# The end of a recurrent kernel: residual, statistics and normalisation of the last pair

## The diff under test

In the tail alone. `x1_rows` is multiplied by the identity into PSUM, and `h_all` (as weights) times the identity is accumulated on it, so that PSUM holds the residual; for chain 1 the batches are spread over two banks, one read by ScalarE in the end and one by VectorE. The statistics and the normalisation read PSUM, and `res2` is no longer written. VectorE, not GpSimd, adds EPS and forms `-mean * rstd`; GpSimd keeps the power. Of chain 1, VectorE normalises 2 batches of the first half and 3 of the second; ScalarE does the rest.

```diff
+            def tail_batches(c, half):
+                on_act = GB if c == 0 else (2, 1)[half]
+                return range(on_act), range(on_act, GB)
+            def tail_bank(c, half, on_dve):
+                return psum[:, BANK[c][((GATE_F, GATE_I), (GATE_G, GATE_O))[on_dve][half]], :]
...
+                def rows_and_residual(c, i, half):
+                    if half == 0:
+                        pe.wait_ge(gate_ready[c], i * n_gates)
+                        pe.wait_ge(res2_ready[c], (i - 1) * 2)
+                    for on_dve, batches in enumerate(tail_batches(c, half)):
+                        if batches:
+                            of = slice(batches[0] * D, (batches[-1] + 1) * D)
+                            nc.tensor.matmul(tail_bank(c, half, on_dve)[:, of], ident[:],
+                                             x1_rows[:, (n_pairs - 1) * 2 * UW + c * UW + half * GW:][:, of],
+                                             start=True, stop=False)
+                    if half == 0:
+                        pe.wait_ge(h_ready[c], i * n_slots)
+                    for on_dve, batches in enumerate(tail_batches(c, half)):
+                        for b in batches:
+                            mm = nc.tensor.matmul(tail_bank(c, half, on_dve)[:, b * D:(b + 1) * D],
+                                                  h_all[c][:, :, half * GB + b], ident[:],
+                                                  start=False, stop=(b == batches[-1]))
+                    mm.then_inc(rows_mm[c], 1)
                 def tail(i):
                     for c in range(2):
-                        rows(c, i, 0, GATE_F)
-                        rows(c, i, 1, GATE_I)
+                        for half in range(2):
+                            rows_and_residual(c, i, half)
...
# ScalarE: out_sb from tail_bank(c, half, False) for tail_batches(c, half)[0], after tail_shift >= n + 1
...
# VectorE
+                def tail_statistics(c, i, half):
+                    dve.wait_ge(rows_mm[c], i * 2 - 1 + half)
+                    ...  bn_stats of each batch from tail_bank(...)
+                def variances(c, i, half):
+                    ...
+                    nc.vector.tensor_scalar(unit_veps[c][:, at], unit_moments[c][:, at, 1], EPS, None,
+                                            ALU.add).then_inc(tail_veps, 1)
+                def shifts(c, i, half):
+                    dve.wait_ge(rstd2_ready[c], i + half)
+                    nc.vector.scalar_tensor_tensor(unit_nmr[c][:, at], unit_moments[c][:, at, 0], -1.0,
+                                                   unit_rstd[c][:, at], ALU.mult, ALU.mult).then_inc(tail_shift, 1)
...
                 def tail(i):
                     halves = [(c, half) for c in range(2) for half in range(2)]
-                    for n in range(len(halves) + 2):
+                    for n in range(len(halves) + 1):
                         if n < len(halves):
                             c, half = halves[n]
-                            residual(c, i, half, (GATE_F, GATE_I)[half])
+                            tail_statistics(c, i, half)
+                        if n > 0:
+                            c, half = halves[n - 1]
+                            moments(c, i * 2 - 1 + half, range(half * GB, (half + 1) * GB))
+                            variances(c, i, half)
                         if n > 1:
                             c, half = halves[n - 2]
-                            moments(c, i * 2 - 1 + half, range(half * GB, (half + 1) * GB))
-                        if 1 <= n <= len(halves):
-                            last_c, last_half = halves[n - 1]
-                            statistics(last_c, i, last_half)
+                            shifts(c, i, half)
                     dve.wait_ge(out_sent[1], 16 * (n_pairs - 1))
-                    dve.wait_ge(shift2_ready[1], i + 1)
-                    for b in (UB - 2, UB - 1):
...
+                    dve.wait_ge(tail_shift, 3)
+                    normalized(0)
+                    shifts(1, i, 1)
+                    dve.wait_ge(tail_shift, 4)
+                    normalized(1)
...
# GpSimd: one power for each half, after tail_veps >= n + 1
```

More of the change, by code:

```diff
@@ L861, in adjacent_residual_kernel @@
             out_sb = s2("out_sb", [D, 2, GW])
-            last_out_ready = sem("last_out_ready")
+            last_out_ready, tail_veps, tail_shift = sem("last_out_ready"), sem("tail_veps"), sem("tail_shift")
             prod_ready, cell_ready, tanh_ready, h_ready, hi_ready, split_ready = (
@@ L1136, in tail @@
                 def tail(i):
[L1137 to L1141, removed]
+                    for n, (c, half) in enumerate(((0, 0), (0, 1), (1, 0), (1, 1))):
+                        act.wait_ge(tail_shift, n + 1)
+                        for b in tail_batches(c, half)[0]:
+                            at, of = slice(b * D, (b + 1) * D), half * GB + b
+                            ins = nc.scalar.activation(out_sb[c][:, half, at], tail_bank(c, half, False)[:, at], ACT.Identity,
+                                                       bias=unit_nmr[c][:, of:of + 1], scale=unit_rstd[c][:, of:of + 1])
+                        ins.then_inc(out_ready[c], 1)
                 pairs(act, body, tail)
@@ L1188, in body @@
                             dve.wait_ge(out_ready[c], i)
+                def tail_statistics(c, i, half):
+                    dve.wait_ge(rows_mm[c], i * 2 - 1 + half)
+                    for on_dve, batches in enumerate(tail_batches(c, half)):
+                        for b in batches:
+                            ins = nc.vector.bn_stats(unit_stats[c][:, half * GB + b, :],
+                                                     tail_bank(c, half, on_dve)[:, b * D:(b + 1) * D])
+                    ins.then_inc(stats2_ready[c], 1)
@@ new lines, in variances @@
+                def variances(c, i, half):
+                    at = slice(half * GB, (half + 1) * GB)
+                    dve.wait_ge(moments2_ready[c], i + half)
+                    nc.vector.tensor_scalar(unit_veps[c][:, at], unit_moments[c][:, at, 1], EPS, None,
+                                            ALU.add).then_inc(tail_veps, 1)
+                def shifts(c, i, half):
+                    at = slice(half * GB, (half + 1) * GB)
+                    dve.wait_ge(rstd2_ready[c], i + half)
+                    nc.vector.scalar_tensor_tensor(unit_nmr[c][:, at], unit_moments[c][:, at, 0], -1.0,
+                                                   unit_rstd[c][:, at], ALU.mult, ALU.mult).then_inc(tail_shift, 1)
@@ new lines, in normalized @@
+                def normalized(half):
+                    for b in tail_batches(1, half)[1]:
+                        at, of = slice(b * D, (b + 1) * D), half * GB + b
+                        ins = nc.vector.tensor_scalar(out_sb[1][:, half, at], tail_bank(1, half, True)[:, at],
+                                                      unit_rstd[1][:, of:of + 1], unit_nmr[1][:, of:of + 1],
+                                                      ALU.mult, ALU.add)
+                    ins.then_inc(last_out_ready, 1)
@@ L1243, in phase2_gpsimd @@
                         pool.wait_ge(out_ready[c], i)
-                for c in range(2):
-                    for half in range(2):
-                        scales(c, slice(half * GB, (half + 1) * GB), n_pairs + half)
+                for n, (c, half) in enumerate(((0, 0), (0, 1), (1, 0), (1, 1))):
+                    at = slice(half * GB, (half + 1) * GB)
+                    pool.wait_ge(tail_veps, n + 1)
+                    nc.gpsimd.tensor_tensor(unit_rstd[c][:, at], unit_veps[c][:, at], minus_half[:, at],
+                                            ALU.pow).then_inc(rstd2_ready[c], 1)
             def phase2_sync(sp):
@@ L1257, in phase2_sync @@
                         sp.wait_ge(out_ready[c], n_pairs + half)
-                        if (c, half) == (1, 1):
-                            sp.wait_ge(last_out_ready, 1)
+                        if c == 1:
+                            sp.wait_ge(last_out_ready, half + 1)
                         sp.dma_start(out[:, pair_cols(n_pairs - 1, c, half)], out_sb[c][:, half]).then_inc(out_sent[c], 16)
```

## What the kernel has to compute

```python
def _layernorm(x, axis=-1, eps=1e-05):
    m = jnp.mean(x, axis=axis, keepdims=True)
    v = jnp.var(x, axis=axis, keepdims=True)
    return (x - m) / jnp.sqrt(v + eps)
...
    x = _layernorm(x + _L0_gnn_ref(x, L0_gnn_W, adj), axis=-1)          # masked attention
    x = _layernorm(x + _L1_gnn_ref(x, adj, Wg0, bg0, Wg1, bg1, Wih, Whh, bih, bhh), axis=-1)
...
# in _L1_gnn_ref: h is replaced by LSTMs over windows of p = 1, 2, 3, 4 tokens, one after the other
    for p in range(1, MAX_SKIP + 1):
        nw = Tv // p
        wins = h[:, :nw * p, :].reshape(Bv * nw, p, Hd)
        last = _lstm_last(Wih[p - 1], Whh[p - 1], bih[p - 1], bhh[p - 1], wins)
        h = h.at[:, jnp.arange(nw) * p + (p - 1), :].set(last.reshape(Bv, nw, Hd))
```

## The kernel as it stood

| | |
|---|---|
| device time, median of 3 | 509.74 us (509.14 to 509.75) |
| profiled execution: its own time, its span | 510.42 us, 508.5 us |
| mean granted TensorE clock, share of full | 0.977 |
| busy share: TensorE, VectorE, ScalarE, GpSimd | 90%, 82%, 74%, 24% |

### One profiled run, no edit

One profiled execution on the slowest core, in us unless ns is written; L12 is line 12 of the kernel. 1 busy time (PEld: TensorE's weight loads), 2 busy tenths in 40 slices (PEclk: granted clock), 3 DMA queues, 4 the chain that ended last, 5 costly groups with the idle time before them and its releaser, 6 DMA issues.

```text
span 508.5 us, 10858 instructions
## 1 busy us (share of the span) xinstructions
PE 458.2 (90%) x3629; PEld 381.4 (75%) x3644; DVE 416.4 (82%) x1015; ACT 374.3 (74%) x764; POOL 122.6 (24%) x171
## 2 busy tenths in 40 slices
PE   6788999999999979979989999899999899999881
PEld 3566788887878766657989588887779895889870
DVE  3889999999999987467777899777998577997675
ACT  1466788888888897766667867788766888666874
POOL 2755454444544322110000204000204002021004
PEclk9899999999999999999999999999999899999895
DMA  5502211121112110100000000002000010000022
GB/s 151 178 11 92 77 64 63 64 64 63 62 62 76 68 45 28 37 0 0 2 1 1 1 1 2 0 1 84 0 0 0 0 49 34 0 0 0 0 82 84
DMA packets 10834, 19.66 MB, mean 39 GB/s; under 512 B 1584, under 2 KB 2480, under 8 KB 10800
## 3 DMA queue, kind: packets, MB, share of 16 engines
q1 hardware_dynamic: 8496, 15.03, 8.9%
q10 hardware_dynamic: 2304, 4.20, 2.2%
HBM read 10.83 MB, written 4.19 MB: 30 GB/s over the span
## 4 chain that ended last, share of the span: by engine, by line
PE 44%; DVE 22%; ACT 22%; issue 9%; ACTq 1%; POOL 1%; DMA 1%; DVEq 0%; SPq 0%; POOLq 0%
PE psum L1011 12%; PE psum L1013 8%; ACT k_or_gates L918 8%; PE psum L284 3%; DVE sc L635 3%; ACT out_sb L1110 3%; PE psum L344 3%; PE psum L351 3%; DVE fc L939 3%; PE psum L302 3%; ACT pr L462 2%; DVE cell L942 2%; ACT tanh_c L925 2%; PE psum L278 2%; PE psum L328 2%
## 5 line engine op out<-in xcount | busy, mean ns | idle before, releaser
L918 ACT ACTIVATE k_or_gates<-psum,b_lstm 128x256 f32<-128x256 f32 (+2 forms) x312 | 151.9, 560 | 22.6 <-PE psum L1013 13.3
L1011 PE MATMUL psum<-h_split,w_hi 128*128 128x256 f32 (+2 forms) x576 | 142.3, 313 | 13.8 <-ACT k_or_gates L918 10.5
L1011 PEld LDWEIGHTS psum<-h_split,w_hi 128*128 128x128 f32 x576 | 101.2, 193 | 19.5 <-ACT k_or_gates L918 12.5
L1013 PE MATMUL psum<-h_step_split,w_hi 128*128 128x256 f32 (+2 forms) x384 | 93.5, 315 | 4.0 <-DVE h_step_split L969 3.7
L1011 PE MATMUL psum<-h_split,w_lo 128*128 128x256 f32 (+2 forms) x288 | 87.6, 310 | 0.0
L925 ACT ACTIVATE tanh_c<-cell 128x512 f32<-128x512 f32 (+2 forms) x88 | 45.2, 514 | 50.7 <-DVE cell L942 33.5
L1013 PEld LDWEIGHTS psum<-h_step_split,w_hi 128*128 128x128 f32 x384 | 65.7, 189 | 9.6 <-DVE h_step_split L969 4.9
L1013 PE MATMUL psum<-h_step_split,w_lo 128*128 128x256 f32 (+2 forms) x192 | 58.5, 311 | 0.0
L1011 PEld LDWEIGHTS psum<-h_split,w_lo 128*128 128x128 f32 x288 | 55.7, 193 | 1.5 <-issue 0.2
L462 ACT ACTIVATE pr<-sc 128x512 f32<-128x512 f32 x64 | 38.8, 640 | 18.4 <-DVE sc L635 18.4
L1232 POOL TENSOR_TENSOR h_split<-h_all,h_split 128x512 fp32r<-128x512 f32 x8 | 13.0, 1629 | 162.9 <-DVE h_split L961 162.9
(11 more groups left out here) (92 smaller groups left out, 843.3 us busy)
## 6 DMA issues: line engine op xcount, KB each, us to landing
xt<-x_cols SPq DMA_DIRECT2D x16, 256.0 KB, 2.9
xr<-x_rows SPq DMA_DIRECT2D x16, 256.0 KB, 2.7
x_rows<-x ACTq DMA_DIRECT2D x16, 256.0 KB, 3.2
out<-out_sb SPq DMA_DIRECT2D x6, 512.0 KB, 2.6
out<-out_sb SPq DMA_DIRECT2D x4, 256.0 KB, 2.0
w_raw<-w_ih SPq DMA_DIRECT2D x3, 256.0 KB, 3.4
w_raw<-w_hh SPq DMA_DIRECT2D x3, 256.0 KB, 3.8
w_in<-w_ih SPq DMA_DIRECT2D x1, 256.0 KB, 4.4
```

The lines of the kernel that those rows point to most:

```text
L918: nc.scalar.activation(gates[c][:, gate, 0:n], psum[:, BANK[c][gate], 0:n], ACT.Tanh if gate == GATE_G else ACT.Sigmoid, bias=b_lstm[:, p ...
L1011: return nc.tensor.matmul(shaped(bank, slot)[:, batches], weights, h_view(h_split[c][:, x_part], slot)[:, batches], **flags)
L1013: return nc.tensor.matmul(bank, weights, h_step_split[c][:, x_part, 0:n], **flags)
```

## On the chip

The kernel needs nearly the same time, 0.38% more.

The changed kernel takes 511.03 us (median of 8 runs, 510.5 to 512.14) against 509.38 us for the kernel before, run beside it on the same chip (8 runs, 508.11 to 510.29). The ratio is 1.0038, 95% interval 1.0024 to 1.0052: slower by about 1.9 us by this ratio (the medians differ by 1.65 us), outside the range that was given.

What follows compares the result with a forecast made beforehand. The prediction took ScalarE's 5.8 us and GpSimd's queue to bound the tail. The last store moves from 505.75 to near 504.4, 1.3 us, of which it took 1.1: 508.6 us, between 507.6 and 510.2.

Steps and rivals of the forecast that it cites:

- TensorE's work in the tail: In the tail, a half costs 0.86 plus four quarter-size products, about 1.9 us; four halves 7.6 us, TensorE ending near 499.5.
- The overlap: Around the last LSTM step: chain 0's part of TensorE's tail work runs while chain 1 finishes that step.
- What comes behind the last statistics: Tail from the last half's statistics, starting near 499.5, through moments, power, shift and three batches to the store near 504.4.
- queue and power: In the tail between moments with EPS and the shift: waiting and the last power last to about 503.2, 2.1 us.
- What the change takes away: In the tail, VectorE loses four additions of 0.67 us, GpSimd all but the 1.0 us power, ScalarE three batches, 1.2 us.
- The way to the other side: TensorE's clock falls early in the tail: chain 1's halves take 7.6 us, not 3.8; kernel 511.2 us; slower's chance 0.15.
- Reading PSUM: In the tail, `bn_stats` may be a little slower from PSUM, losing part of 1.3 us; 1.1 us was taken.

## Review

### Why the prediction was wrong

The main cause: the 16 small products of the tail read their weights, one batch of `h_all`, with a step of 8 elements, and an f32 product with such weights takes 0.45 us instead of 0.22 us. Each half then costs TensorE 2.66 us, the statistics of the last three halves wait 4.1 us for it in all, and the tail is 12.63 us long instead of 10.47. (The tail is the time from the last LSTM output to the end of the normalisation.) With neighbouring columns of `x1_rows` as weights in place of `h_all` (which leaves `h_all` out of the residual), and nothing else altered, the weight loads went from 335 to 192 ns, the tail to 8.92 us and the kernel to 507.45 us, 0.9964 of the kernel before; with every eighth column of `x1_rows` as weights, loads and tail were again 335 ns and 12.61 us. Why a step of 8 slows these products no run shows.

- **TensorE's work in the tail: the step that failed.** The prediction priced a half at "0.86 and four quarter-size products, about 1.9 us", and let TensorE end 4.25 us after the last LSTM output (499.5 against 495.25). The 0.86 us was right (0.87 measured). The four products were sized by their columns alone, as a quarter of a product whose weights lie side by side and are loaded once for 512 columns. They measured 1.79 us instead of about 1.0, and TensorE ended 7.82 us after the last LSTM output (501.17 - 493.35). With contiguous weights it ended 4.11 us after it, which is the forecast. The overlap fell with the price: chain 0's halves, which were to be done while chain 1 finishes its last step, ended 2.50 us after the last LSTM output (495.85 - 493.35).
- **What comes behind the last statistics: right in size.** The forecast was 4.9 us from their start to the last store; the changed kernel took 4.78 us (501.20 to 505.98), and 4.77 us with contiguous weights (498.55 to 503.32). Its term "queue and power", 2.1 us, was there as two powers back to back (1.98 us for both). What was not seen is that VectorE's order makes this queue, as it puts a half's moments behind the next half's statistics. With the moments right behind their own statistics the tail was 0.85 us shorter, while the kernel, at 1.0027 of before, stayed slower.
- **What the change takes away: right in what moves, and worth more than forecast where TensorE is quick.** The residual additions leave VectorE, GpSimd is no longer a queue of four operations, ScalarE has 11 batches instead of 14. The forecast gain was 1.1 us; it was 1.8 us with contiguous weights and 1.4 us with transposes in place of the small products, which give the whole residual. Moving the small operations and three batches gains nothing by itself: with transposes and additions as before, and the rest of the change kept, the kernel took 509.48 us, 1.0007 of before and not to be told from it, as ScalarE saved 1.44 us on its batches and started 1.22 us later, waiting for a shift that VectorE now forms.
- **The way to the other side: right time by luck, wrong mechanism.** The prediction named TensorE as the risk, by a clock that falls, and 511.2 us for it; the kernel took 511.03 us. But the granted clock stayed at 1.00 until 501.2 us, while TensorE was busy throughout; the products were slow at full clock. Nor does 511.2 follow from the risk's own terms: last statistics at 503.4 and 4.9 us behind them end at 508.3 instead of 505.75, which added to the 509.74 us of before gives about 512.3. Because the risk was tied to the clock alone, it got too small a chance and the range ended below the time.
- **Reading PSUM: right that it costs a little.** `bn_stats` took 0.89 us for a half against 0.84 from SBUF. The three batches of VectorE, priced from SBUF at 0.3 us each, took 1.05 us from PSUM.

The Trainium skill, page "TensorE: Matmul & The Clock Gate", section "LDWEIGHTS (loading the stationary operand)", gives a weight load's time by the number of its columns alone, which here is 128 in every case. This case's traces disagree: 192 ns with neighbouring columns and 335 ns with a step of 8, for the same tensor, type and count, so the measurement decides.

### What to carry to other kernels

Before a transpose is replaced by a product with the identity, look at how the weights lie: an f32 product whose weight columns are 8 elements apart took twice as long as one with neighbouring columns, while f32 transposes of the same data kept their pace (four in 0.60 us, as with neighbouring columns). Price a small product from a row with the same columns and the same layout of its weights, not as a fraction of a wide product. Where one engine feeds another in pieces and is late, let each piece run through to its end before the consumer waits for the next piece: VectorE's order, with a half's moments behind the next half's statistics, cost 0.85 us here. What it costs where TensorE is quick was not run; with contiguous weights, too, the last two powers ran back to back, 1.98 us.

### What the hardware showed that was not expected

- The step of the weights: loads of 128 f32 columns for a product took 335 ns with a step of 8 elements and 192 ns with neighbouring columns, and the product 0.45 us against 0.22 us. Other steps were not tried.
- The same step lengthens a transpose's load and not its pace: 188 ns with the step and 141 ns for neighbouring columns of another tensor, four transposes in 0.60 us either way.
- An f32 transpose issued without the start flag added to what an earlier product had left in PSUM: in the kernel with transposes in place of the small products, four transposes and one 512-column product made the residual sum in 1.31 us of TensorE time per half, against 2.66 us by products alone.
- VectorE's scaling of 128 f32 columns took 0.60 us for two and 0.86 us for three from SBUF (with the residual put back on VectorE), 0.73 and 1.05 us from PSUM (in the changed kernel). The Trainium skill, page "VectorE: DVE Perf Modes", section "Mode 2×_2P — use both read ports for one tensor", says that a one-tensor operation reads SBUF through two ports and PSUM through one; the difference agrees in direction, and no run here shows the ports themselves.
